# Four cross-attention layers: the order of the waits ahead of an instruction, and of the first work on VectorE and ScalarE

**Profile.** The page is one execution under the profiler, slowest core; times in us unless marked ns, Lnnn a source line. Parts: engine busy times, 40 slices in busy tenths (PEclk is TensorE's granted clock), DMA queues, the critical chain, the costliest instruction groups (busy, mean ns, idle before and its releaser), DMA issues. The chain is left out here.

```text
span 273.0 us, 5228 instructions; the slowest of 8 cores (271.5 to 273.0 us)
## 1 busy us (share of the span) xinstructions
PE 236.4 (87%) x1817; PEld 151.6 (56%) x1817; DVE 160.3 (59%) x559; ACT 123.1 (45%) x262; POOL 49.3 (18%) x123
## 2 busy tenths in 40 slices
PE   6779988899989999677988797997988889899996
PEld 3545454554565875353544464544644454479995
DVE  6796447955438946789455575457924693352111
ACT  4666614475236472132752202134681357555552
POOL 7821020321430100401113421230101110110000
PEclk9999999999999999998999999999999999999999
DMA  6250795501002500050010000002500100000000
GB/s 145 58 132 1 222 296 157 162 1 32 0 0 47 152 20 0 18 158 11 3 25 6 2 0 0 2 1 49 166 1 2 27 2 4 0 4 0 2 0 19
DMA packets 10225, 13.15 MB, mean 48 GB/s; under 512 B 1120, under 2 KB 7384, under 8 KB 10072
## 3 DMA queue, kind: packets, MB, share of 16 engines
q1 hardware_dynamic: 10056, 12.79, 16.7%
q10 hardware_dynamic: 144, 0.04, 0.1%
HBM read 10.27 MB, written 0.13 MB: 38 GB/s over the span
## 5 line engine op out<-in xcount | busy, mean ns | idle before, releaser
L1505 ACT ACTIVATE P<-ST 128x512 f32<-128x512 f32 (+1 forms) x96 | 51.5, 588 | 22.8 <-PE ST L1156 14.8
L947 PE MATMUL SA<-max_pick,identb 128*128 128x512 bf16 x124 | 31.0, 379 | 0.0
L2032 DVE TENSOR_REDUCE NEG<-SA 128x2 f32<-128x512 f32 x48 | 29.6, 682 | 1.4 <-PE SA L1110 1.2
L1197 PE MATMUL W<-P,V 128*32 128x256 f32 (+1 forms) x384 | 24.1, 375 | 1.9 <-ACT P L1505 1.1
L1647 POOL TENSOR_TENSOR RS<-MV,minus_half 128x2 f32<-128x2 f32 x15 | 10.6, 707 | 78.8 <-DVE MV L1838 78.8
L2028 DVE CUSTOM_DVE_ANT_0 HB<-SA,mask_q 128x256 f32<-128x256 f32 x64 | 22.5, 417 | 0.5 <-PE SA L1110 0.4
L2038 DVE COPY OG<-W 128x256 f32<-128x256 f32 x12 | 5.1, 424 | 27.0 <-PE W L1197 27.0
L1575 ACT ACTIVATE HB<-ST,COL 128x256 f32<-128x256 f32 x32 | 15.0, 473 | 12.7 <-PE ST L1247 11.8
L1110 PE MATMUL SA<-PK,PQ 128*128 128x256 bf16 (+1 forms) x96 | 15.8, 268 | 5.5 <-DVE PK L2010 1.8
L1682 POOL TENSOR_SCALAR HL<-NEG 128x8 bf16<-128x8 f32 x24 | 5.7, 236 | 80.2 <-DVE NEG L2032 41.8
L1483 ACT ACTIVATE PQ<-W,ones_row 64x512 bf16<-64x512 f32 x20 | 13.6, 682 | 13.3 <-PE W L1054 13.1
(11 more groups left out here) (294 smaller groups left out, 441.2 us busy)
## 6 DMA issues: line engine op xcount, KB each, us to landing
EXPERT<-in_expert_mats SPq DMA_DIRECT2D x8, 512.0 KB, 5.4
ROW<-in_rows SPq DMA_DIRECT2D x1, 1796.0 KB
SQ<-Q SPq DMA_DIRECT2D x36, 32.0 KB
MAT<-in_mats SPq DMA_DIRECT2D x2, 512.0 KB, 12.1
MAT<-in_mats SPq DMA_DIRECT2D x1, 768.0 KB, 13.1
MAT<-in_mats SPq DMA_DIRECT2D x1, 704.0 KB, 5.3
SK<-K SPq DMA_DIRECT2D x18, 32.0 KB
MAT<-in_mats SPq DMA_DIRECT2D x1, 516.0 KB, 13.8
```

What stands on the lines that cost most here:

```text
L947: pe.matmul(SA[0][:, :], identb[:, :], max_pick[:, :, :].rearrange("p j c -> p (j c)"), start=True, stop=True)
L1197: last = pe.matmul(bank[32 * j:32 * j + 32, first:SEQ], v[:, kt, at:at + PV_ROWS], P[:, *probs(g, j, kt * SEQ, SEQ - first)], start=(kt == ...
L1505: act.activation(P[:, *probs(st.g, st.k, 0, used)], ST[n % EXP_BANKS][:, 0:used], ACT.Exp, scale=ATTN_SCALE).then_inc(sem["prob"], 1)
L2032: ins = dve.tensor_reduce(dst, tile, AX.X, ALU.max)
```

**Starting point.**

- time, median of 3 runs: 275.05 us
- profiled execution: its time, its span: 274.78 us, 273.0 us
- spans of the 8 cores: 271.5 to 273.0 us
- busy: TensorE (fillers in it), VectorE, ScalarE, GpSimd: 236.4, 160.3, 123.1, 49.3 us
- idle ScalarE before L1437 (turned input), waiting for TensorE: 24.0 us in 9 waits
- idle VectorE before L1847 (norm), waiting for GpSimd's root: 7.7 us in 10 waits

**Reference program.**

```python
# layers 0, 1 and 3, in outline
h  = layernorm(x + mha(x, x))            # self attention
h2 = layernorm(h + mha(h, ctx))          # cross attention
x  = layernorm(h2 + relu(h2 @ w1 + b1) @ w2 + b2)
# layer 2: the same with elu(q)+1, elu(k)+1 and no softmax; ctx goes through an encoder layer first
# layer 3: normalises first, and ends in
#   x + sum of the two experts of highest logit, weighted by their softmax
...
```

**Modification.** Ahead of many instructions the wait for the data is moved to the first place, and the waits for banks, weights and constants behind it, on TensorE above all and in some steps of VectorE and ScalarE. No wait is dropped from the path of data; `experts_loaded` is waited for behind the turned input. On VectorE the filling of `select_k` and `V[0]` moves from ahead of the first turned input to behind it, and the two change places. On ScalarE the fills of `SK[1]` and `SK[2]` (`room1`, `room2`) move from later places to right behind the first turned input.

```diff
 ORDER = """
-load0 load1 x a0q a0ql a0k a0qs0 mb a0ks0 a0ks1 room1 a0m0/0 a0w ...
-masks a0m1/2 a0m1/3 room2 a0m2/0 ...
+load0 load1 x room1 room2 a0q a0ql a0k a0qs0 mb a0ks0 a0ks1 a0m0/0 a0w ...
+masks a0m1/2 a0m1/3 a0m2/0 ...
...
 def turn(st):                                   # TensorE
-                    banks = halves(st)
                     for t in range(TT):
                         if kind == "norm":
 
                             pe.wait_ge(sem[f"normed{s}"], by[st.after[1]].base.get(f"normed{s}", 0) + t + 1)
                         elif kind == "affine":
                             pe.wait_ge(sem["summed"], st.own["summed"] - TT + t + 1)
+                        if t == 0:
+                            banks = halves(st)
                         half_done(st, t, pe.transpose(banks[t][:, half_slice(t)], src[:, t, :], identf[:, :]))
...
 def queries(st):
-                    bank, w = wide(st.w), weights(st.weight)
                     for t in range(TT):
                         turned_half(st, t)
+                        if t == 0:
+                            bank, w = wide(st.w), weights(st.weight)
...
 def stack(st):
-                    pe.wait_ge(selects_q if q else selects_k, 1)
...
-                    bank = wide(st.w)
                     for part in range(3):
                         pe.wait_ge(sem[names[part]], (low if part else made).end[names[part]])
+                        if part == 0:
+                            bank = wide(st.w)
+                            pe.wait_ge(selects_q if q else selects_k, 1)
...
 def maxima(st):
+                    tile_last = st.g >= PICKED_GROUPS or st.g and by[f"{st.attn}k"].s
+                    if tile_last:
+                        pe.wait_ge(sem["stile"], n - MAX_BANKS + 1)
...
+                        pe.wait_ge(sem["k_picked"], by[f"{st.attn}ks{st.g}"].end["k_picked"])
+                        pe.wait_ge(sem[odd], stacked.end[odd])
                         pe.wait_ge(sem["q_even"], stacked.end["q_even"])
-                        pe.wait_ge(sem[odd], stacked.end[odd])
-                        pe.wait_ge(sem["k_picked"], by[f"{st.attn}ks{st.g}"].end["k_picked"])
...
 def out_turn(st):
-                    banks = halves(st)
                     for t in range(TT):
                         pe.wait_ge(sem[st.of], st.own[st.of] - (TT - t - 1) * (st.of == "out_scaled"))
+                        if t == 0:
+                            banks = halves(st)
...
 # the same in out_product, up (chunk), down and expert of TensorE,
 # and in stats, normalise, centre, low, keys, addz, down, lin_out and expert of VectorE
...
-                link(dve.memset(V[0][:, :, :], 0.0))                       # VectorE, at the start
-                dve.memset(v_heads(V[0], HD), 1.0) \
-                   .then_inc(v0_filled, 1)
-                dve.wait_ge(selects_cleared, 1)
-                dve.wait_ge(identity_made, 2)
-                for part, blocks in enumerate(K_BLOCKS):
...
+                def first_constants():
+
+                    dve.wait_ge(selects_cleared, 1)
+                    dve.wait_ge(identity_made, 2)
+                    for part, blocks in enumerate(K_BLOCKS):
...
+                    ins.then_inc(selects_k, 1)
+                    link(dve.memset(V[0][:, :, :], 0.0))
+                    dve.memset(v_heads(V[0], HD), 1.0) \
+                       .then_inc(v0_filled, 1)
...
                 for st in steps:
                     if st.kind in kinds:
                         kinds[st.kind](st)
+                    if st.name == "x":
+                        first_constants()
```

More of the change, by code:

```diff
@@ L507 @@
 ORDER = """
-load0 load1 x a0q a0ql a0k a0qs0 mb a0ks0 a0ks1 room1 a0m0/0 a0w a0m0/1 a0qs1 a0m0/2 a0m0/3 a0m1/0 a0s0 a0m1/1 c
-masks a0m1/2 a0m1/3 room2 a0m2/0 a0n0 a0e0/0 a0e0/1 a0m2/1 a0m2/2 a0s1 a0e0/2 a0m2/3 a0e0/3 a0m3/0 a0m3/1 a0n1
+load0 load1 x room1 room2 a0q a0ql a0k a0qs0 mb a0ks0 a0ks1 a0m0/0 a0w a0m0/1 a0qs1 a0m0/2 a0m0/3 a0m1/0 a0s0 a0m1/1 c
+masks a0m1/2 a0m1/3 a0m2/0 a0n0 a0e0/0 a0e0/1 a0m2/1 a0m2/2 a0s1 a0e0/2 a0m2/3 a0e0/3 a0m3/0 a0m3/1 a0n1
 a0e1/0 a0s2 a0n2 a0m3/2 a0m3/3 a0e1/1 a0e1/2 a0v0 a0s3 a0n3 a0e1/3 a0e2/0 a0e2/1 a0e2/2 a0v1 mn a0e2/3 a1k a0e3/0
@@ L1102, in maxima @@
                         pe.wait_ge(sem["rest_masked"], st.g - PICKED_GROUPS + 1)
-                    if n >= MAX_BANKS:
+                    if n >= MAX_BANKS and not tile_last:
                         pe.wait_ge(sem["stile"], n - MAX_BANKS + 1)
@@ L1121, in exps @@
                     query, key = stacks_of(st, 128)
+                    if n >= EXP_BANKS:
+                        pe.wait_ge(sem["prob"], n - EXP_BANKS + 1)
                     if st.mask in (0, 1) and g == 0 and st.k == 0:
                         pe.wait_ge(sem["mask_turned"], by["masks"].end["mask_turned"])
-                    if n >= EXP_BANKS:
-                        pe.wait_ge(sem["prob"], n - EXP_BANKS + 1)
                     j = st.k
@@ L1227, in out_product @@
                     if not st.acc:
-                        banks = halves(st)
                         for t in range(TT):
                             turned_half(st, t)
+                            if t == 0:
+                                banks, w = halves(st), weights(st.wo)
                             half_done(st, t, pe.matmul(banks[t][:, half_slice(t)], OF[st.s][:, half_slice(t)],
-                                                       weights(st.wo), start=True, stop=True))
+                                                       w, start=True, stop=True))
                         return
@@ L1240, in out_product, with chunk @@
                         turned_half(st, t)
+                        if t == 0:
+                            w = weights(st.wo)
                         half_done(st, t, pe.matmul(banks[t][:, half_slice(t)], OF[0][:, half_slice(t)],
-                                                   weights(st.wo), start=False, stop=True, skip_group_check=True))
-                def chunk(st, bank, w, src, c):
+                                                   w, start=False, stop=True, skip_group_check=True))
+                def chunk(st, bank, w, src, c, also):
                     if c:
+                        also()
                         return pe.matmul(bank[:, 0:T], w, src[:, :], start=True, stop=True)
@@ L1256, in up, with free @@
                     src = {"XT": XT[0], "ET": ET}[st.x]
[L1257 to L1263, removed]
-                def down(st):
+                    def free(c):
+                        if c == 0:
+                            weights(st.w1)
+                        if st.s:
+                            wide(st.w + c)
+                        else:
+                            pe.wait_ge(sem["prob"], st.base["prob"] + c - EXP_BANKS + 1)
+                    for c in range(st.chunks):
+                        bank = W[bank_at[st.w + c]] if st.s else ST[(st.base["prob"] + c) % EXP_BANKS]
+                        chunk(st, bank, mat(st.w1, c, 128), src, c, lambda: free(c)) \
+                            .then_inc(wide_full if st.s else prob_full, 1)
+                def down(st):
+                    made = by[f"{st.name}u"]
+                    onto = bool(st.b2) and not st.mask
+                    if not onto:
+                        what = "hidden" if st.s else "prob"
+                        pe.wait_ge(sem[what], made.base.get(what, 0) + 1)
                     banks = halves(st)
-                    onto = bool(st.b2) and not st.mask
                     if onto:
@@ L1273, in down @@
                         add_x(banks)
-                    made = by[f"{st.name}u"]
                     for c in range(st.chunks):
[L1276 to L1279, removed]
+                        if c or onto:
+                            what = "hidden" if st.s else "prob"
+                            pe.wait_ge(sem[what], made.base.get(what, 0) + c + 1)
                         for t in range(TT):
@@ L1296, in lin_q @@
                     src = {"XT": XT[0], "ET": ET}[st.q]
+                    bank = wide(st.w)
                     all_turned(st)
-                    pe.matmul(wide(st.w)[:, 0:T], weights(st.weight), src[:, :], start=True, stop=True) \
+                    pe.matmul(bank[:, 0:T], weights(st.weight), src[:, :], start=True, stop=True) \
                       .then_inc(wide_full, 1)
@@ L1351, in expert @@
                     w, e = st.w, st.e
-                    if e == 0:
-                        pe.wait_ge(experts_loaded, 16 * EXPERTS)
                     if e >= 1:
@@ L1359, in expert, with free @@
                             n = st.base["prob"] + c
-                            pe.wait_ge(sem["prob"], n - EXP_BANKS + 1)
-                            chunk(st, ST[n % EXP_BANKS], EXPERT[:, 0, e, c * 128:(c + 1) * 128], XT[0], c + e) \
+                            def free():
+                                pe.wait_ge(sem["prob"], n - EXP_BANKS + 1)
```

(41 more changed lines are left out.)

**Effect.** Run time went down by 1.1%.

Measured side by side, the changed kernel takes 272.44 us (median of 4 runs, 271.36 to 272.82) against 275.27 us of the kernel before; the ratio is 0.9894, with a 95% interval of 0.9855 to 0.9932. It is faster, by about 2.8 us of these medians. One run each of the kernel before (290.64 us), of the start alone (292.85 us, cores 0 to 3 at a mean granted clock of 0.858 to 0.875) and of TensorE's waits with the start (284.02 us, cores 2 and 3 at 0.891 and 0.892) was slow, and the medians here include it while the ratios do not. The three other runs of the kernel before have a median of 275.05 us, and the 22 runs of it beside the first experiments 274.81 us, so a gain of 2.4 us fits the times as well.

What follows compares the result with a forecast made beforehand. The prediction took the chain of hand-overs between engines, not one engine, as the bound: 275.05 - 2.4 (waits) - 0.4 (start) = 272.2 us, set at 272.4 us for absorbed hand-overs, range 270.8 to 274.2 us.

Steps and rivals of the forecast that it cites:

- the data's wait on the instruction saves some 0.06 us at a hand-over: At engine hand-overs such as the turn: with the data's wait first, the consumer starts some 0.06 us sooner.
- forty such hand-overs on the chain: Six attentions with about five each, about ten more in feed-forward, linear attention and norms: 40 x 0.06 = 2.4 us.
- the first maxima gain too: First maxima of the attentions, listed among the reordered sites: hand-over some 0.06 us sooner with the data's wait first.
- the start gives 0.4 us: Kernel start: VectorE's copy of the turned input goes ahead of the constants, first attention 0.4 us earlier.
- The two fills: ScalarE at the start: free from 4.44 us, two fills of 1.06 us fit in until 6.56.
- the forecast 6.6: Start of ScalarE's query copy, forecast near 6.6 us instead of 7.04, behind the two fills.
- The strongest way to the other side: Several sites where bank or other operand comes last lose 0.06 us each, fills delay query copy: 275.8 us; slower 0.05.

Runs made afterwards that it cites:

- the start alone: Kernel before with only the earlier first turned input on VectorE and ScalarE's two fills behind it, all waits in old order: 274.14 us, ratio 0.9954.
- TensorE's waits with the start: Changed kernel with VectorE's and ScalarE's waits back in their old order: 272.52 us, ratio 0.9896.
- the first experiments: Four kernels: only the start changed (274.14 us), only the waits (272.87), changed kernel with a met wait added in front (275.19) or behind (273.50).

**Why the prediction came out right, and where its terms were off.**

The prediction was 272.4 us, in a range of 270.8 to 274.2; measured were 272.44 us. The main cause is the order of the waits on TensorE: where several waits stand ahead of an instruction, only the first is put on the instruction itself (it rides), the others become wait instructions ahead of it, and the change puts the data's there in most places. The traces show that at 233 places: a met wait put in front stands on 233 weight loads, the same wait put behind stands in 233 wait instructions. With TensorE's new waits and the new start, and VectorE's and ScalarE's waits as before, the time from GpSimd's first norm root to a core's last instruction (mean of the cores at full clock; the stretch, in what follows) was 230.23 us; with the new start alone it was 231.77 us. That is 1.54 us of about 2.4 us that a core at full clock gained (271.7 to 269.3 us in the mean). The cause is the place and not only the count: with one more wait, long met, put in front of the others at all 233 places where two or more stand ahead of a TensorE instruction the kernel took 275.19 us, with the same wait behind them 273.50 us, and the stretch differed by 1.42 us, near the 1.54 found the other way.

- That the data's wait on the instruction saves some 0.06 us at a hand-over was right. At the turn ahead of the last attention VectorE's end to TensorE's weight load went from 0.12 to 0.05 us, at both products of a feed-forward from 0.11 to 0.05 or 0.06. The traces show the data's wait in a wait instruction of 51 ns at 211.4 us before and on the weight load after, and 0.05 us from the data to the weight load with it there against 0.07 to 0.12. With the met wait in front the data's wait is in a wait instruction again, which is recorded from 207.9 us on for 2.20 us; why the old order took 0.12 and one more met wait in front only 0.07 stays open.
- That there are forty such hand-overs on the chain, worth 2.4 us, was too large a term. All new waits together gave 231.76 - 229.88 = 1.88 us, TensorE's 1.54, which is about 24 hand-overs of 0.065 us net. The forecast spread the gain over all attentions and layers, and it isn't spread so: from the first to the fourth norm root the time was 38.36 us before and 38.40 with the new waits, so nothing was gained there, and all of it behind. Two things are seen to eat part of it. At some turns TensorE was busy with its own fillers when the data came: in the kernel before, the first norm's half was ready at 40.72 + 0.41 = 41.13 us, the fillers ended at 41.49, and the turn started at 41.50 us (core 0), so the order of its waits made no difference there. And at some places the change made the hand-over slower, as below. How much each took wasn't measured.

```profile
39.60 1.89 PE L947 MATMUL SA<-max_pick,identb 128*128 128x512 bf16 x7
...
40.72 0.41 DVE L1847 TENSOR_SCALAR R<-W,MV,RS 128x128 f32<-128x128 f32 x1 [0.83 <-POOL RS L1647]
...
41.50 0.14 PEld L979 LDWEIGHTS W<-identf,R 128*128 128x128 f32 x1 [0.50 <-DVE R L1847]
```

- That the first maxima gain too: this step failed. The change puts the key stack's wait first. Where the keys come from the context they are long there and the query stack comes last, so the wrong wait rides, and the one for the even half of the query stack (L1098) is in a wait instruction of 51 ns at 212.6 us: by estimate TensorE's weight load starts 0.18 us behind VectorE's first copy of the query stack instead of 0.11. Putting the queries' wait first again restored 0.11, but the stretch stayed (229.94 against 229.87 us), so this cost nothing in the end: at the last attention VectorE, which takes the maxima, was busy with its second copy until 213.31 us and started at 213.33.
- VectorE's and ScalarE's own waits had no term. They gave 0.36 us net: with only these put back as before, the stretch was 230.23 us against 229.87. In one place they lost; the last section has it.
- That the start gives 0.4 us was right in kind and about in size. With the start alone the first root on GpSimd came 39.91 - 39.52 = 0.39 us earlier and the kernel took 274.14 us against 274.81; in the changed kernel that root came 0.51 us earlier. The two fills went into ScalarE's idle time, as forecast; the query copy started at 6.25 us and not at the forecast 6.6, since the two took 1.99 us and not 2 x 1.06 and the weights came 0.26 us sooner in that execution.
- The strongest way to the other side, 275.8 us because banks or other operands come last, didn't happen on balance. It did at the first maxima.

Terms and total meet within the noise: 1.88 + 0.51 = 2.4 us is what cores at full clock show, while the medians of the measurement differ by 2.8 us, with an interval of 1.9 to 4.0 us (0.68% to 1.45% of 275.27), and against the 22 later runs of the kernel before, with a median of 274.81 us, the difference is 2.4 us. In those 22 runs 37 of 176 cores had a mean granted clock of 0.994 or less, in the 4 of the changed kernel 2 of 32; whether the change makes such falls rarer wasn't tried.

That the forecast total came within 0.1 us is luck: the 2.4 us for the waits was 0.5 us more than the 1.88 us that all of them gave, 0.36 us of these came from engines without a term, and the four runs of the changed kernel lie between 271.36 and 272.82 us.

**What to carry to other kernels.**

In a kernel bound by hand-overs between engines, look at idle time that the profile calls "issue" ahead of an instruction with several waits, and put the wait that is met last first in the program, so that it rides on the instruction; here that is 0.05 to 0.07 us each and 1.9 us in 275. That need not be the data's: the change puts the bank's wait first at the later maxima and at the query product of the linear attention, which wasn't tried by itself. Choose it per call site by the trace, since "the data" are often two operands and only one comes last. Don't let the same wait stand a second time behind it; that this costs time is argued below, not shown. Ahead of the first product, fills and constants that aren't needed yet belong into the idle time behind the first input; here that brought the first root 0.39 us forward.

**What the runs showed of the hardware that was not expected.**

Waits that are long met still cost. With one more met wait behind the others at 233 places ahead of TensorE's instructions, where the data's wait still rides, the stretch from the first norm's root to the end grew by 0.64 us, 230.51 against 229.87; with it in front it grew by 2.06 us, to 231.93.

The same may be at work in the changed kernel on VectorE. The change puts the wait for ScalarE's first query part in front, but a helper that follows waits for it again, behind the wait for TensorE's product. The timeline before and after, both core 0:

```profile
43.19 0.47 ACT L1447 ACTIVATE Q<-W,COL 128x256 bf16<-128x256 f32 x1
...
43.75 0.48 DVE L1927 SCALAR_TENSOR_TENSOR QR<-W,COL,Q 128x256 f32<-128x256 f32 x1 [0.43 <-ACT Q L1447]
```

```profile
42.49 0.46 ACT L1473 ACTIVATE Q<-W,COL 128x256 bf16<-128x256 f32 x1
...
43.15 0.48 DVE L1956 SCALAR_TENSOR_TENSOR QR<-W,COL,Q 128x256 f32<-128x256 f32 x1 [0.51 <-ACT Q L1473]
```

From ScalarE's end to VectorE's start it was 0.09 us (43.75 less 43.66) and is 0.20 (43.15 less 42.95). The time from the first to the second root, which has the first attention on the context in it, agrees: 22.85 us before, 22.95 with the change, 22.84 with VectorE's waits put back. That the repeated wait is the reason is argued from the order of the waits; a kernel without it wasn't run.

A core's granted clock can fall for a moment in the middle of the kernel. In the profiled execution of the kernel before, core 2 stood at a mean of 0.73 of full speed from 125 to 130 us, after 5 us in which its products were busy 2.58 of 5.00 us, and core 0 at 1.00 with 2.62 of 5.00 us (windows view of both: length, busy us and count of each engine, granted clock, DMA share, GB/s):

```profile
120.00:125.00 5.00, 2.58 (x22) 1.74 (x21) 4.93 (x11) 1.60 (x4) 0.44 (x2) 1.00 0.59 202
125.00:130.00 5.00, 4.43 (x22) 2.35 (x23) 4.90 (x13) 1.49 (x3) 1.30 (x4) 0.73 0.00 0
```

```profile
120.00:125.00 5.00, 2.62 (x22) 1.75 (x20) 4.92 (x11) 1.64 (x4) 0.44 (x2) 1.00 0.64 205
125.00:130.00 5.00, 4.14 (x29) 2.23 (x30) 4.90 (x13) 2.33 (x5) 1.25 (x4) 1.00 0.00 0
```

It cost core 2 about 1.2 us (from its fifth norm root at 109.17 to the seventh at 145.19 it is 36.02 us, on core 0 from 109.21 to 144.01 it is 34.80), and four of eight cores had it there before (0.68 to 0.73), one in the changed kernel's profiled execution (0.66). That is half the size of the change itself, and the reason why the traces were compared on cores at full clock. What sets it off isn't shown: in the same 5 us the products of cores 1 and 6 were busy 2.58 us too, and their clock stayed at 1.00.
